# An attention and MLP kernel of two layers: prologue and first attention in one block of programs, the second ada table within the steps, attention biases as weight rows

### What is the reference?

```python
ada = silu(cond) @ w_ada + b_ada                      # one row of 6*288 for each sequence
shift_a, scale_a, gate_a, shift_f, scale_f, gate_f = split(ada, 6)
h = ln(x) * (1 + scale_a) + shift_a
q, k, v = split(h @ w_qkv + b_qkv)                    # 16 heads of 18
x = x + gate_a * (softmax(q @ k.T * 18 ** -0.5) @ v @ w_proj + b_proj)
h = ln(x) * (1 + scale_f) + shift_f
x = x + gate_f * (gelu(h @ w_fc1 + b_fc1) @ w_fc2 + b_fc2)      # layer 0
# layer 1: the same attention; its MLP is
#   sum over the 2 chosen of 4 experts of gate weight * (gelu(h @ w1[e] + b1[e]) @ w2[e] + b2[e])
```

### What does the change do?

The first block of programs is gone; its work stands at the head of attention(0)'s programs. The loads are issued in another order: half of layer 0's ada table, the attention weights, four tiles of X, the other half; each table slice has 288 columns. Layer 1's ada table is loaded into the place of X's last 18 tiles, multiplied after steps 1 and 2, and those tiles of X are loaded after step 3. The ada bias is one more row of the product, so it has 33 rows in its last part. The routing constants, the blank rows and the other stores move to later steps. The attention biases become two more rows (high and low part) of the split weights, met by two rows of ones in the activations, for queries, keys, values and projection alike; `load_small`, `value_bias` and `proj_bias` go. The diff, cut to its core:

```diff
+        XADA = TILES - 18
+
+        def wada(l, k, j, rows):
+
+            return X[0:rows, XADA + 6 * k + j, :] if l else wada0[0:rows, k, j * D:(j + 1) * D]
...
+        def load_bias(sp, l):
+
+            for w, c0 in BCOLS(l):
+                n = w.shape[0]
+                sp.dma_start(wrawC[BIAS:W_TAIL, c0:c0 + n], w.unsqueeze(0).to_broadcast([2, n])).then_inc(w1_in, 16)
...
+        def load_brow(sp, l):
+
+            for w, c0 in BCOLS(l):
+                n = w.shape[0]
+                sp.dma_start(brow[BIAS + 1:W_TAIL, c0:c0 + n], w.unsqueeze(0)).then_inc(brow_in, 16)
...
-        def load_small(eng, l):
-            for q in range(2):
-                src = bass.AP(b_qkv[l].tensor, b_qkv[l].offset + q * D, [[HG * HD, HG], [1, HROWS], [HD, HEADS // HG]])
-                for h in range(HG):
-                    eng.dma_start(bqk[l][h * HROWS:(h + 1) * HROWS, q * (HEADS // HG):(q + 1) * (HEADS // HG)],
-                                  src[h], allow_slow_non_contiguous=True).then_inc(small_in[l], 16)
...
+        def load_ada0(sp, half):
+            c0, c1 = half * 3 * D, (half + 1) * 3 * D
+            sp.dma_start(wada0[:, 0:2, c0:c1], w_ada[0][0:2 * P, c0:c1].rearrange("(s p) n -> p s n", p=P)).then_inc(wada_in[half], 16)
...
+        def load_ada1(sp):
+            for k in range(2):
+                sp.dma_start(X[:, XADA + 6 * k:XADA + 6 * k + 6, :].rearrange("p j n -> p (j n)"),
+                             w_ada[1][k * P:(k + 1) * P, :]).then_inc(wada_in[2], 16)
...
+        def ada_product(pe, n):
+            l, j = divmod(n, 6)
+            if j % 3 == 0:
+                pe.wait_ge(wada_in[2 if l else j // 3], 64 if l else 48)
+            if 2 <= n < 5:
+                pe.wait_ge(ada_sb, n - 1)
+            elif n >= 5:
+                pe.wait_ge(ada_cp, n - 4)
+            for k, rows in enumerate((P, P, TAIL + 1)):
+                mm = pe.matmul(tbank[n % 2][0:NSEQ, 0:D], scT[0:rows, k, :], wada(l, k, j, rows), start=(k == 0), stop=(k == 2))
             mm.then_inc(ada_mm, 1)
...
-            def _(sp):
-                sp.dma_start(cnd[:, :], cond).then_inc(cond_in, 16)
-                load_ada(sp, 0)
-                load_ada(sp, 1)
-                load_w1(sp, 0)
-                load_w1C(sp, 0)
-                load_x(sp, 0, x_first)
-                for q in range(1, 4):
-                    load_x(sp, q, x_rest)
-                for l in range(LAYERS):
...
-                for c in range(SLICES):
-                    split_w1_hi(act, 0, c)
...
+        def ada_copy(act, n):
+            act.wait_ge(ada_mm, n + 1)
+            act.activation(ada_part(n), tbank[n % 2][0:NSEQ, 0:D], ACT.Copy).then_inc(ada_cp, 1)
...
+        def store_ada0_rest(sp):
+            sp.wait_ge(ada_sb, 3)
+            sp.dma_start(gate_a[0], ada[0][:, 2 * D:3 * D]).then_inc(gates_out[0], 16)
+            sp.wait_ge(ada_cp, 3)
+            sp.wait_ge(ada_one, 1)
+            sp.dma_start(mod_f[0], ada[0][:, 3 * D:5 * D]).then_inc(gates_out[0], 16)
+            sp.dma_start(gate_f[0], ada[0][:, 5 * D:6 * D]).then_inc(gates_out[0], 16)
...
+        def start_sync(sp):
+            sp.dma_start(cnd[:, :], cond).then_inc(cond_in, 16)
+            load_ada0(sp, 0)
+            load_w1(sp, 0)
+            load_w1C(sp, 0)
+            load_bias(sp, 0)
+            load_x(sp, 0, 4, x_first)
+            sp.wait_ge(brow_zero, 1)
+            load_brow(sp, 0)
+            load_ada0(sp, 1)
+            sp.wait_ge(ada_sb, 2)
+            sp.dma_start(mod_a[0], ada[0][:, 0:2 * D]).then_inc(mod_out, 16)
+            sp.wait_ge(mod_out, 16)
...
+        def start_scalar(act):
+            act.wait_ge(cond_in, 16)
+            act.activation(scond, cnd[:, :], ACT.Silu).then_inc(silu_done, 1)
+            act.wait_ge(const_done, 3)
+            for i in range(2):
+                for t in range(2):
+                    act.activation(hs[i][BIAS:W_TAIL, 4, t * P:(t + 1) * P], ones[BIAS:W_TAIL, :], ACT.Copy).then_inc(h_one, 1)
+            for c in range(SLICES):
+                split_w1_hi(act, 0, c)
...
+            pe.wait_ge(silu_sb, 3)
+            for n in range(6):
+                ada_product(pe, n)
...
+            for n in range(3):
+                dve.wait_ge(ada_mm, n + 1)
+                src = tbank[n % 2][0:NSEQ, 0:D]
+                if n == 1:
+                    dve.tensor_scalar(ada_part(n), src, 1.0, None, ALU.add).then_inc(ada_sb, 1)
+                else:
+                    dve.tensor_copy(ada_part(n), src).then_inc(ada_sb, 1)
+            for c in range(SLICES):
+                split_w1_lo(dve, 0, c)
...
+                    if l == 0:
+                        start_sync(sp)
                     mod_load(sp, moda_bc, mod_a[l], 0, moda_in)
-                    for b in range(2):
-                        gate_load(sp, l, b)
-                    mod_load(sp, modf_bc, mod_f[l], 0, modf_in)
-                    if l == 0:
-                        load_small(sp, 1)
-                        load_bup(sp)
-                        sp.wait_ge(blank_done, 2)
-                        sp.dma_start(total[TOKENS:TOKENS + MB, :].rearrange("(t p) c -> p t c", p=P),
-                                     blank[:, :, H0:PAYLOAD]).then_inc(blank_out, 16)
+                    if l:
+                        for b in range(2):
+                            gate_load(sp, l, b)
+                        mod_load(sp, modf_bc, mod_f[l], 0, modf_in)
+                    else:
+                        load_ada1(sp)
+
+                    def start_more(s):
+
+                        if s == 0:
+                            store_ada0_rest(sp)
+                            load_x(sp, 4, XADA, x_mid)
+                        if s == 1:
+                            sp.wait_ge(gates_out[0], 48)
+                            for b in range(2):
+                                gate_load(sp, 0, b)
+                            mod_load(sp, modf_bc, mod_f[0], 0, modf_in)
+                        if s == 2:
+                            load_wg(sp)
+                            load_bup(sp)
+                        if s == 3:
+                            sp.wait_ge(ada_mm, 12)
+                            load_x(sp, XADA, TILES, x_rest)
+                            store_ada1(sp)
+                        if s == 4:
+                            sp.wait_ge(bias_in, 16 * 5)
+                            sp.dma_start(bup_d.rearrange("e p m -> p e m"), bup_all[:, :, :]).then_inc(bup_out, 16)
+                            sp.wait_ge(blank_done, 2)
+                            sp.dma_start(total[TOKENS:TOKENS + MB, :].rearrange("(t p) c -> p t c", p=P),
+                                         blank[:, :, H0:PAYLOAD]).then_inc(blank_out, 16)
+                            sp.wait_ge(w_bias, 1)
+                            load_brow(sp, 1)
+                        for n in range(max(0, 3 * s - 15), min(max(0, 3 * s - 12), SLOT_BLOCKS)):
+                            sp.dma_start(rows1[n * MB:(n + 1) * MB, :].rearrange("(t p) c -> p t c", p=P),
+                                         blank[:, :, :]).then_inc(blank_out, 16)
...
                 @block.scalar
                 def _(act):
-                    act.activation(warm[:, 0:1], mhalf[:, 0:1], ACT.Exp)
+                    if l == 0:
+                        start_scalar(act)
+                        act.wait_ge(w_hi, SPLIT)
                     for part in range(2):
                         for dst, src in head_columns(P, part):
                             act.activation(dst, src, ACT.Copy).then_inc(w2_done, 1)
+                    if l == 0:
+                        for n in range(3, 6):
+                            ada_copy(act, n)
+                    act.activation(warm[:, 0:1], mhalf[:, 0:1], ACT.Exp)
                     for t in range(2):
...
-                                act.activation(qkT[q][:, g, :], gemm[n % 2][:, 0:BLK], ACT.Identity,
-                                               bias=bqk[l][:, col:col + 1]).then_inc(qk_sb, 1)
+                                act.activation(qkT[q][:, g, :], gemm[n % 2][:, 0:BLK], ACT.Copy).then_inc(qk_sb, 1)
...
+                        start_vector(dve)
+                        dve.wait_ge(w_lo, SPLIT)
+                        dve.wait_ge(const_done, 5)
+                        dve.wait_ge(brow_in, 32)
+                    bias = w5[BIAS:W_TAIL, 4, :]
+                    dve.scalar_tensor_tensor(out=bias, in0=bias.bitcast(F32), scalar=sign[BIAS:W_TAIL, 0:1],
+                                             in1=brow[BIAS:W_TAIL, :], op0=ALU.mult, op1=ALU.add).then_inc(w_bias, 1)
...
-                    value_bias()
-                    after = {1: proj_bias, 3: rest_of_x}
+                    after = {}
                     if l == 0:
+                        dve.wait_ge(x_first, 16)
+                        after[1] = lambda: dve.wait_ge(x_mid, 16)
+                        after[XADA // 2 - 1] = lambda: dve.wait_ge(x_rest, 16)
```

(154 more changed lines are left out.)

203 lines of the change are left out of this document (51 added, 152 removed).

### What did one profiled run look like?

How to read it: one execution, slowest core, us unless ns; L and a number is a source line. 1 busy time by engine, 2 the same in 40 slices (tenths; PEclk the granted TensorE clock), 3 DMA queues, 4 the chain that set the end, 5 groups by cost and what they waited for, 6 DMA issues and landing times. The chain is left out here.

```text
span 1710.4 us, 37681 instructions
## 1 busy us (share of the span) xinstructions
PE 1559.1 (91%) x15108; PEld 1416.8 (83%) x15108; DVE 1051.9 (61%) x2533; ACT 706.8 (41%) x1626; POOL 445.5 (26%) x456
## 2 busy tenths in 40 slices
PE   5599999995999996999999997399999999999993
PEld 1599999984898995899999986288988988888883
DVE  2468787865767676577877764245555555555551
ACT  1366666653444433666666542122222322223220
POOL 1001111110001012011333324314443444434442
PEclk9699999997999998999999995599999999999996
DMA  9735566537366753022343435556877878778745
GB/s 289 173 93 142 148 166 168 153 109 212 98 225 204 227 182 83 27 75 73 110 113 113 113 114 191 193 193 223 268 214 257 252 224 266 214 256 254 235 122 143
DMA packets 137519, 295.78 MB, mean 173 GB/s; under 512 B 23840, under 2 KB 97920, under 8 KB 132352
## 3 DMA queue, kind: packets, MB, share of 16 engines
q1 hardware_dynamic: 118000, 261.15, 48.2%
q0 software_dynamic: 17664, 32.06, 8.6%
q10 hardware_dynamic: 1680, 0.15, 0.1%
HBM read 219.26 MB, written 78.77 MB: 174 GB/s over the span
## 5 line engine op out<-in xcount | busy, mean ns | idle before, releaser
L291 PE MATMUL scores<-hs,up 128*128 128x512 f32 (+1 forms) x1701 | 440.3, 399 | 4.0 <-DVE hs L1490 4.0
L291 PEld LDWEIGHTS scores<-hs,up 128*128 128x128 f32 (+1 forms) x1701 | 309.2, 190 | 61.3 <-DVE hs L1490 5.0
L1473 ACT ACTIVATE gel<-scores,bup 128x512 f32<-128x512 f32 x171 | 117.8, 689 | 420.9 <-PE scores L291 420.9
L1570 DVE CAST gelu_hi<-gel 128x512 fp32r<-128x512 f32 x243 | 109.3, 450 | 287.2 <-ACT gel L1473 286.6
L291 PE MATMUL gemm<-hs,wqk 128*128 128x256 f32 (+1 forms) x1792 | 244.0, 288 | 4.7 <-ACT qkT L749 3.3
L291 PEld LDWEIGHTS gemm<-hs,wqk 128*128 128x128 f32 (+1 forms) x1792 | 223.3, 190 | 8.8 <-ACT qkT L749 4.4
L1638 PE MATMUL probT_ps<-dn,gelu_hi 128*128 128x288 f32 x972 | 207.6, 302 | 0.9 <-DVE y L1513 0.9
L1638 PE MATMUL gemm<-dn,gelu_hi 128*128 128x288 f32 x972 | 200.4, 295 | 0.0
L1638 PEld LDWEIGHTS probT_ps<-dn,gelu_hi 128*128 128x128 f32 x972 | 163.9, 189 | 16.8 <-issue 1.7
L1423 POOL DMA_INDIRECT total<-y,idx x76 | 128.3, 1688 | 175.3 <-DVE y L1524 158.5
L1572 DVE TENSOR_TENSOR gelu_lo<-gel,gelu_hi 128x512 fp32r<-128x512 f32 x243 | 168.7, 694 | 8.4
(11 more groups left out here) (190 smaller groups left out, 2482.8 us busy)
## 6 DMA issues: line engine op xcount, KB each, us to landing
dn<-dn_d SPq DMA_DIRECT2D x19, 2736.0 KB, 10.3
up<-up_d SPq DMA_DIRECT2D x19, 2304.0 KB, 9.2
rows<-blank SPq DMA_DIRECT2D x33, 588.0 KB, 7.4
moda_bc<-mod_a SPq DMA_DIRECT2D x64, 288.0 KB
modf_bc<-mod_f SPq DMA_DIRECT2D x64, 288.0 KB, 6.9
htok<-rows SPq DMA_DIRECT2D x19, 588.0 KB, 12.6
gate_bc<-gate_a SPq DMA_DIRECT2D x64, 144.0 KB
up_d<-up SPq DMA_DIRECT2D x8, 1152.0 KB, 5.6
```

Source lines behind the costliest of these rows:

```text
L291: mm = pe.matmul(dst, stationary(a, rows), moving(b, rows), start=(n == 0), stop=(n == len(PAIRS) - 1))
L1473: act.activation(gel[n % 3][:, :], up_ps[n % 2], ACT.Gelu_apprx_tanh, bias=bias[:, m:m + 1]).then_inc(gelu_sb[l], 1)
L1570: dve.tensor_copy(gelu_hi[n % 3][:, :], gel[n % 3][:, :]).then_inc(g_hi[l], 1)
```

### How long did it take before?

| | us |
|---|---|
| time before, median of 3 runs (lowest to highest) | 1712.63 (1710.04 to 1720.46) |
| profiled execution: its own time | 1712.12 |
| profiled execution: span | 1710.4 |
| PE busy | 1559.1 (91% of the span) |
| DVE busy | 1051.9 (61%) |
| ACT busy | 706.8 (41%) |
| POOL busy | 445.5 (26%) |

### What happened to the run time?

| | before | after |
|---|---|---|
| time, median (lowest to highest), us | 1712.59 (1710.04 to 1720.46) | 1691.67 (1687.84 to 1692.56) |
| profiled execution: its own time, us | 1712.12 | 1691.96 |
| profiled execution: span, us | 1710.4 | 1690.3 |
| PE busy, us | 1559.1 | 1561.1 |
| ACT busy, us | 706.8 | 692.7 |

A forecast was written before the change was run, and what follows sets the result against it. The start was taken as a chain of loads with DMA already at 298 GB/s, so fewer bytes must move first. Scores about 19 us earlier plus layer 1's 1 to 2 us: 1712.6 - 20.5 = 1692 us, range 1681 to 1704.

The forecast's parts named there:

- The start at 29 us: Head of the kernel: fewer bytes loaded first, so PE's first block transposes start at 29 us, 19.5 us earlier.
- The stall of the second step: Second step: moda_bc kept VectorE idle 15.7 us, PE lost about 10; the small and blank stores queued ahead move away.
- The six products in the steps: Second ada table's six products, now inside the steps, cost 10 to 14 us of PE against the gains.
- The bias product, layer 0: First steps of layer 0: the 3.7 us bias product goes, counted within the scores' gain of about 19 us.
- The bias product, layer 1: Layer 1 saves its own bias product, 1 to 2 us.
- the forecast 19 us at the first scores: The scores, at 77.9 us before, come about 19 us earlier in work done.
- The rival way: Steps 1 to 3: modulation rows queue behind loads, stalling 3 x 15.7 = 47 us, giving 1740; slower by over 1%: 0.04.

### Why was the prediction right, and where two of its terms were not?

The time was forecast as 1692 us, a gain of 20.5, and is 1691.7, a gain of 20.9 us. The main cause is what was forecast: PE's first step starts 19.6 us earlier, at 29.04 us and not 48.67, and VectorE's wait of 15.7 us for the second modulation rows is gone, against 10.6 us of products that now stand inside the steps. 19.6 + 11.8 - 10.6 = 20.8 us, where 11.8 us is what PE lost by that wait.

- **The start at 29 us.** The reasoning was: 4.2 MB at the measured 298 GB/s plus 4 us, then three products at the slow rate of the head, 3.0 us each. The trace after has the second half of the table arriving as PE waits for it at 17.3 us (forecast 18), the last product done near 27.2 us (28), each of the three at 3.3 us, and the transposes at 29.04 us (29), after a wait of 1.86 us for VectorE. The order of the work is needed for it: with only layer 1's table loaded ahead of the weights again the transposes start at 33.3 us and the kernel takes 1697.8 us; with its products ahead too they start at 53.3 us and it takes 1706.2 us, in one block of programs throughout. What the joined block adds was not separated. Before, 11.8 us passed between PE's last product and the first transposes, in which all engines met and VectorE made the head columns; after it is 1.9 us.
- **The stall of the second step.** PE's loss was put at about 10 us. With only the small loads and blank rows moved in the kernel before, and spread out, it took 1701.05 us, 11.3 us less; in its profile the first addition to X is 10.3 us earlier although the first step starts 1.5 us later, which makes 11.8. The cause was sharper than the prediction had it. In the trace before, SyncE could have issued the fetch of the next modulation rows at 49 us, when the first block was normalised; it was issuing 23 other transfers from 46.3 to 60.7 us (20 small loads and three stores of blank rows of 0.6 MB), 0.62 us each in the mean, and got to the fetch 11.7 us late. The rows then landed 8.5 us after issue, behind the blank rows. The rows of the kernel before are shown behind this list. (The Trainium skill, "DMA: Bandwidth & Descriptors", section "Queues, rings and completion order", has each DMA engine take one queue's descriptors in the order in which they were issued; the 8.5 us behind the 0.6 MB stores agree.)
- **The six products in the steps.** Forecast at 10 to 14 us, they took 2 x 5.29 = 10.6. Put at the head they took 19.6 us. Against the kernel before this is no gain: its four slices of the second table ran at 5.0 us a pair, 10 us in all.
- **The bias product, layer 0: this term was wrong.** Its removal was counted as 3.7 us gained. With a product of the same size put back the kernel took 1690.6 us against 1691.7 without it, in executions that differ by 10 us; in its profile the first scores start 1.2 us later, 0.4 of them from a later first step. Part of it ran where PE otherwise waits 1.2 us for VectorE's split of the normalised rows, and the 14 value matmuls behind it took 2.25 us against 3.61.
- **The bias product, layer 1: wrong too.** One to 2 us were forecast. From the first block transposes to the last weighted values, attention(1) took 361.7 to 365.3 us in four profiled kernels with such a product and 363.4 to 364.1 in three without it. No gain shows, and the lead over before is 20.3 us where mlp(0) begins and 20.1 at the end.
- **What made up for them.** About 5 us were counted for the two bias products, of which about 1 us shows. Against them, PE's loss in the stall was taken as 10 us where it was 11.8, and the table's products were charged near the top of their 10 to 14 us where 10.6 were due: 19.5 + 10 + 3.7 comes to the forecast 19 us at the first scores only if 14 are taken off. The lead at the first addition to X was 22.3 us where about 19 was forecast, and about 1.8 us of it went again by the ninth block. That loss was seen, in waits of PE of 0.43 and 0.87 us among others, and not tested. The closeness of the total, 0.4 us, is luck in part: it owes something to errors of opposite sign.
- **The rival way.** It was that the modulation rows queue behind the tables and the late tiles of X in steps 1 to 3, which would have given 1740 us. In the trace after that wait is 0.48 us in step 1. But the danger was real: in the kernel before with the same small transfers issued in one go after step 4, VectorE waited 10.45 us for the modulation rows and the kernel took 1707.5 us, where it took 1701 with them spread out.

SyncE's issues in the kernel before, from the first block's normalisation to the late fetch:

```profile
48.01 0.95 DVE L861 SCALAR_TENSOR_TENSOR xh<-xh,rstd,moda_bc 128x288 f32<-128x288 f32 x2 [0.19 <-POOL rstd L649]
...
54.11 2.77 SPq L365 DMA_DIRECT2D bup_all<-b  x4
...
56.92 1.99 SPq L575 DMA_DIRECT2D total<-blank  x1
...
58.95 1.68 SPq L581 DMA_DIRECT2D rows<-blank  x2
...
60.67 1.38 SPq L525 DMA_DIRECT2D moda_bc<-mod_a  x1
```

### What carries over to other kernels?

Look at what an issuing engine has in its program ahead of the one transfer that is waited for: 23 issues at 0.62 us each delayed a fetch by 11.7 us, and most of them moved in one lump delayed a later one; spread over the steps they cost nothing that shows. At the head of a kernel, order loads and products by the first step's need; 2 MB and six products that nothing needs yet cost 14.5 us there. Do not count removed matmuls as time if they ran beside a wait while the clock was low: of 3.6 us put back, 0.8 us were left at the first scores here, and nothing clear of the scatter in the kernel's time.

### What did the runs show of the hardware?

PE's matmuls at the head ran at near half speed for long, as at the lower level of its clock, 1.2 GHz. With all the second table's products at the head, the rows show six products of 288 columns in 19.63 us, 3.3 us each, where the same product took 1.76 us within the steps; PE was without a break in matmuls from 23.4 to 52.8 us. In the kernel before, slices of 432 columns went from 4.5 to 2.5 us each after 9.0 us. Other executions of that same code differ: in one the first pair of slices took 6.50 us, in another the first two pairs 9.44 and 6.54 us. In none of the four profiled kernels with 288-column slices did the products at the head become fast; that came only in the value matmuls, or the bias product, behind the first block transposes. What makes the difference was not tried and stays open.

The granted clock of the profile does not show it. The busy times of the six slow products:

```profile
33.20:52.80 19.60, 19.59 (x37) 6.16 (x36) 0.00 (x0) 2.42 (x6) 0.00 (x0) 1.00 0.39 120
```

It lists a granted clock of 1.00 for matmuls that took nearly twice the time that they took elsewhere. Up to there the trace holds no record of the clock: its first one is a rise to the full level at 60.1 us, amid 14 value matmuls that took 3.50 us and just ahead of key and query matmuls at full speed. So a 1.00 ahead of the first record says nothing, and the durations are the evidence. (The Trainium skill, "TensorE: Matmul & The Clock Gate", section "Seeing it yourself", warns that clock events in a profile are not always to be trusted. Here the first record fits the durations; what misleads is the stretch ahead of it.)
